# Forming the attention output y one row tile later relative to the scores

### Which function is being tuned?

```python
xf = x.reshape(b, c, n)                       # b = 32, c = 256, n = 32 * 32
g_x = conv1x1(xf, Wg, bg).transpose(0, 2, 1)  # 128 channels
theta_x = conv1x1(xf, Wth, bth).transpose(0, 2, 1)
phi_x = conv1x1(xf, Wph, bph)
f = jnp.einsum('bnc,bcm->bnm', theta_x, phi_x)
f_div_C = jax.nn.softmax(f, axis=-1)
y = jnp.einsum('bnm,bmc->bnc', f_div_C, g_x)
wy = conv1x1(y.transpose(0, 2, 1), Ww, bw)
z = batchnorm(wy) * gamma + beta + x
...
a = sign(z)
out = batchnorm(conv3x3(a, alpha * sign(w))) * gamma1 + beta1 + z
```

### What was edited?

The quarter tables are shifted. The first half of a quarter is now issued at odd tiles and the second at even ones: quarter 0 at tiles 5 and 6 instead of 4 and 5, and so on. ScalarE's move of a quarter comes two tiles later than before, at the same tile positions but for the quarter before (quarter 0 at tile 0 of the next image instead of tile 6). VectorE's and GpSimd's casts follow it, the store of an image's y moves from tile 6 to tile 7, and the early work on the last image is adjusted.

```diff
-        Y_EVAC = {0: (-1, 1), 2: (-1, 2), 4: (-1, 3), 6: (0, 0)}
-        Y_RUN = {0: (-1, 2), 2: (-1, 3), 4: (0, 0), 6: (0, 1)}
+        Y_EVAC = {0: (-1, 0), 2: (-1, 1), 4: (-1, 2), 6: (-1, 3)}
+        Y_RUN = {5: (0, 0, 0), 6: (0, 0, 1), 7: (0, 1, 0), 0: (-1, 1, 1),
+                 1: (-1, 2, 0), 2: (-1, 2, 1), 3: (-1, 3, 0), 4: (-1, 3, 1)}
...
-                    if t == 6 and in_batch(b - 1):
+                    if t == 7 and in_batch(b - 1):
...
-                    if isinstance(b, int) and (b, t) == (B - 1, NT - 1):
-                        continue
...
-                    if t == 7 and in_batch(b - 2):
+                    if t == 7 and in_batch(b - 2) and not (isinstance(b, int) and b == B - 1):
                         add_gram(b - 2)
...
-                    if isinstance(b, int) and (b, t) == (B, 2):
+                    if isinstance(b, int) and (b, t) == (B, 3):
                         y_gram(B - 2, B)
...
-                    db, q = Y_RUN[t - t % 2]
+                    db, q, second = Y_RUN[t]
                     if in_batch(b + db):
-                        y_part(b + db, (par + db) % 2, q, t % 2)
+                        y_part(b + db, (par + db) % 2, q, second)
```

### What did one profiled run look like?

How to read it: one execution, slowest core, us unless ns; L and a number is a source line. 1 busy time by engine, 2 the same in 40 slices (tenths; PEclk the granted TensorE clock), 3 DMA queues, 4 the chain that set the end, 5 groups by cost and what they waited for, 6 DMA issues and landing times.

```text
span 1495.7 us, 30749 instructions
## 1 busy us (share of the span) xinstructions
PE 1385.9 (93%) x9164; PEld 825.0 (55%) x9164; DVE 1322.7 (88%) x2204; ACT 1190.0 (80%) x1757; POOL 437.8 (29%) x394
## 2 busy tenths in 40 slices
PE   6999999999999999999999998989999999999920
PEld 2666666666666666666666665654444444444410
DVE  5888899889988998899889998878888888999976
ACT  5888888888888888888888876756777776888866
POOL 4444345434543454345434544210000000000000
PEclk9999999999999999999999999999999999999965
DMA  6998998899888888898888899979999998677789
GB/s 195 193 201 205 212 217 203 210 211 217 203 209 212 217 203 210 212 216 203 209 211 216 203 229 200 210 180 317 334 331 321 331 330 295 222 254 260 260 313 388
DMA packets 654373, 357.55 MB, mean 239 GB/s; under 512 B 603520, under 2 KB 604416, under 8 KB 654080
## 3 DMA queue, kind: packets, MB, share of 16 engines
q1 hardware_dynamic: 654336, 357.10, 87.0%
HBM read 122.69 MB, written 83.89 MB: 138 GB/s over the span
## 4 chain that ended last, share of the span: by engine, by line
PE 85%; DVE 6%; DMA 3%; issue 2%; ACT 2%; SPq 0%; POOL 0%; DVEq 0%; ACTq 0%
PE psum L1203 22%; PE psum L1116 20%; PE psum L1027 14%; PE psum L1028 14%; PE psum L1029 14%; DMA out<-zb 2%; PE psum L1073 2%; DVE p L778 1%; DVE p L774 1%; DMA pT<-p 1%; ACT zb L647 1%; DVE zb L1018 1%; ACT p L543 0%; ACT raw L625 0%; DVE zb L937 0%
## 5 line engine op out<-in xcount | busy, mean ns | idle before, releaser
L774 DVE TENSOR_SCALAR_CACHE_REDUCE p<-psum 128x1024 f32<-128x1024 f32 x256 | 312.3, 1220 | 84.3 <-PE psum L1116 84.2
L1116 PE MATMUL psum<-tp 128*128 128x512 f16 x1536 | 375.1, 380 | 4.6 <-POOL tp L473 4.6
L778 DVE SCALAR_TENSOR_TENSOR p<-p,rden 128x1024 bf16<-128x1024 f32 x255 | 361.0, 1416 | 3.1 <-ACT p L543 2.6
L571 ACT ACTIVATE p<-psum,shift 128x1024 f32<-128x1024 f32 x256 | 284.7, 1112 | 92.3 <-DVE p L774 91.7
L543 ACT ACTIVATE p<-p,rden 128x1024 f16<-128x1024 f32 x256 | 293.9, 1148 | 70.3 <-DVE rden L757 69.0
L1027 PE MATMUL psum<-pT,g 128*128 128x256 f16 x1024 | 279.5, 273 | 23.3 <-issue 21.3
L1029 PE MATMUL psum<-pT,g 128*128 128x256 f16 x1024 | 279.6, 273 | 0.0
L1028 PE MATMUL psum<-pT,g 128*128 128x256 bf16 x1024 | 279.6, 273 | 0.0
L1116 PEld LDWEIGHTS psum<-tp 128*128 128x128 f16 x1536 | 147.9, 98 | 164.7 <-POOL tp L473 4.8
L489 POOL TENSOR_TENSOR y<-y 128x256 f16<-128x256 f32 x127 | 96.7, 761 | 448.5 <-DVE y L720 448.5
L481 POOL TENSOR_TENSOR x<-x 128x512 bf16<-128x512 f32 x126 | 193.9, 1539 | 23.5 <-ACT x L567 23.4
(11 more groups left out here) (151 smaller groups left out, 2277.0 us busy)
## 6 DMA issues: line engine op xcount, KB each, us to landing
xb<-x SPq DMA_DIRECT2D x32, 1024.0 KB, 8.7
z_scratch<-zb SPq DMA_DIRECT2D x32, 1024.0 KB, 10.7
out<-zb SPq DMA_DIRECT2D x64, 512.0 KB, 3.0
x<-x SPq DMA_DIRECT2D x31, 1024.0 KB, 5.8
xb<-z_scratch SPq DMA_DIRECT2D x44, 512.0 KB, 4.7
y_scratch<-y SPq DMA_DIRECT2D x32, 512.0 KB, 2.9
yb<-y_scratch SPq DMA_DIRECT2D x32, 512.0 KB, 5.8
words<-z_scratch SPq DMA_DIRECT2D x17, 512.0 KB, 5.5
```

What stands on the lines that cost most here:

```text
L571: eng.activation(p32[:, t % 2], S[t % 2].rearrange("p a n -> p (a n)"), ACT.Exp, bias=shift[:, t % 2:t % 2 + 1], scale=SCORE_F, accum_out= ...
L774: eng.tensor_scalar(p32[:, t % 2], S[t % 2].rearrange("p a n -> p (a n)"), -SCORE_F, None, ALU.mult, ALU.min, accum_out=shift[:, t % 2:t % ...
L778: eng.scalar_tensor_tensor(p16_lo[:, nt % RING], p32[:, nt % 2], rden[:, nt % 2:nt % 2 + 1], p16[:, nt % RING, 0], op0=ALU.mult, op1=ALU.s ...
L1116: last = eng.matmul(S[t % 2][:, h], tp16[:, par, 0, stat, rows], tp16[:, par, 1, mov, h * HALF:(h + 1) * HALF], start=(stat == 0 and mov = ...
```

### How long did it take before?

| What | Value |
|---|---|
| Time, median of three runs | 1493.81 us (1491.89 to 1498.42) |
| The profiled execution's own time / its span | 1497.46 us / 1495.7 us |
| TensorE (PE) busy | 1385.9 us, 93% |
| VectorE (DVE) busy | 1322.7 us, 88% |
| ScalarE (ACT) busy | 1190.0 us, 80% |
| GpSimd (POOL) busy | 437.8 us, 29% |
| Idle of TensorE just before the L1027 y matmuls | 23.3 us, of which 21.3 us without a recorded releaser |
| Eviction of y to `y32` (L552), one in the timeline | 0.46 us |

### What was predicted before the run?

The prediction took the attention stage as bound by TensorE, busy 99.08 of 100 us. It summed 4 us steady, 4 and 2 us in the last images, minus 1 us at the end: 9 us faster, 1485 us, between 1475 and 1497.

### What happened to the run time?

Change in run time: -1.1%.

The kernel after takes 1478.64 us (median of four runs, 1477.26 to 1480.61) against 1495.47 us for the kernel before in the same comparison: ratio 0.9892, 95% interval 0.9874 to 0.9910. That is 16.8 us less by the medians, where 9 had been forecast; the time lies inside the forecast range. The span of the profiled execution fell from 1495.7 to 1475.5 us. These 20.2 us are 3.4 more than the medians differ, because the profiled run of before was slower than its median and that of after faster (1497.46 and 1477.26 us).

The account below looks back on a forecast made before the run.

Parts of the forecast that it names:

- main step: Waits ahead of y groups in the last images, 3.38 and 1.78 us, were read as probability transposes not yet landed.
- The steady images: Steady part of the attention stage: 4 us counted as gain, its waits for transposes being short.
- the ceiling: Steady work: about 1 us idle per 100 us on TensorE, so reordering can return roughly 7 us at most.
- The last four images: Last images, where VectorE also prepares convolution weights: 4 us gained between 880 and 930 us, and 2 us after.
- One tile of slack: One more row tile, about 3.6 us, between transpose and y matmuls; said to cover both waits, 5.2 us.
- what follows: Last images: 2 us gained from the 1.78 us wait behind a 9.03 us transpose and waits from 960 to 985 us.
- The drain: Stage end: later store and transpose of y directly ahead of the last probability transpose, charged 1 us; leftover y matmuls hidden.
- The way to the other side: Y buffer refilled one tile after eviction: 0.1 us lost in 128 quarters, tail costing 3 us, gives 1510 us; slower 0.10.

### Why was the prediction right in direction and too small?

**The cause.** TensorE works in order and met its y matmuls before the transposed probabilities had landed; the scores and projections behind them had to wait too. One row tile more between transpose and use removes most of these waits: 28 waits of 18.3 us with no recorded releaser became four of 3.8 us, and each of the 28 had ended 0.06 us after a transpose landed. Two kernels that differed only in TensorE's order, all other engines following the same tables, took 1482.48 us with y one tile later and 1498.17 us with the old order. So TensorE's order alone is worth a ratio of 0.990, and the whole change measured 0.9892 (0.9874 to 0.9910). Moving, casting and storing y later with the old order gave 1.0024 (1.0014 to 1.0034) against the kernel before. That the two ratios come so close is partly luck: between the two kernels only 3.8 us lay in the 25 steady images, because there the wait had already gone with the later move and casts, against 8.85 us in the change itself. The prediction read these waits as transposes not yet landed; that was its main step, and it held. The sizes of its terms did not.

**The steady images: expected 4 us, traced 8.85 us.** The prediction took TensorE's idle time in a window, about 1 us in 100, as the ceiling (about 7 us), and counted part of it. That ceiling was too low. A steady image fell from 29.92 to 29.57 us, 1.2%, while the idle share had been 0.9% in the window that was read and 0.7% from 200 to 800 us (busy 596.03 of 600). The matmuls are pipelined and their ends are modelled, so a y group that started 0.39 us late showed as an idle time of 0.23 us. The Trainium skill, "Perfetto Trace Analysis", section "Identifying the Most-Contended Engine", says that matmul busy time is a poor measure of how near a kernel is to its limit, because matmuls are pipelined; this trace agrees: 99.08% busy still left 1.2% to be had. The steady loss sat at one y group per image, that of tile 6: with only this group delayed by 0.87 us, the Gram matmuls put ahead of it in the old kernel, the time fell to 1488.73 us, ratio 0.9962, and 5.3 us of that came in the steady images.

**The last four images: expected 6 us, traced 9.05 us.** The prediction capped the stretch from 880 to 930 us at 5 us, the idle time of VectorE, and counted 4. That was sound: VectorE's busy time rose from 44.99 to 49.49 us, and image 29, with the wait of 3.38 us, fell from 36.63 to 32.15 us. The clock came back with it: 0.93 to 1.00 in this window. One tile of slack was expected to cover the wait whole; 0.88 us of it is left, at a transpose that took 6.96 us to land. The term that was mis-sized is what follows, 2 us expected: images 30 and 31 gave 2.8 and 1.9 us up to the last row tile. The wait of 1.78 us there stands behind a transpose of 9.03 us, but that one had landed; the group waited for the transpose of the next row tile, which landed 0.06 us before its weights were loaded.

**The first three images: not counted, 4.6 us in the traces.** The y groups of images 0 and 2 waited as well, up to 1.4 us each. Image 0 fell from 28.00 to 26.27 us and image 2 from 32.13 to 29.84. For image 0 this is hardly chance: with only the Gram matmuls moved, an edit that acts from image 2 on, it took 27.99 us. For image 2 there is no second trace of the old order of work, and how much of its 2.3 us is from run to run is open. The 0.57 us ahead of the first tile can be chance, since the old kernel and the one with the Gram matmuls moved differ by 1.3 us there. The profiled executions lie 20.2 us apart by span, the medians 16.8.

**The drain: expected 1 us lost, traced 2.68 us.** The prediction named the right suspects, the later store and transpose of y, but the transpose does more than stand ahead of the last probability transpose: the Gram matmuls wait for it (2.15 us), and the rest of the stage lies behind them. With the store and that transpose one tile earlier, on a kernel with y one tile later and a drain of 17.91 us, the drain was 13.25 us and the time 1478.58 us instead of 1482.48. With the old order of TensorE and a later move and store the drain was 16.77 us, so it grew without the new order too. On the kernel after itself this edit was not run.

**The way to the other side did not come.** The prediction feared that a y buffer would be needed before its eviction, and put the margin before the change at 2.4 us. That was a misreading: the y group it took, at 447.06 us, writes the other buffer, and the freed one is refilled at 450.31 us. The margin was 5.67 us, and with one tile less it was 1.95 us at the place shown in the timeline. That was enough in the steady images: TensorE waited for the eviction twice in the whole stage, 2.3 us together, the longer one (2.14 us) in the drain.

**Left open.** The steady wait at tile 6 also vanished when TensorE kept its old order and only the move, casts and store were placed later (29.85 us an image, with smaller gaps elsewhere). There VectorE's pass ahead of the transpose of row tile 3 took 1.50 us instead of 2.14, and the transpose landed before the scores of tile 6 had ended. Why this pass was shorter is open.

### What carries over to other kernels?

When an engine that works in order reads something that a long chain of other engines and a DMA make, put the read one step later as soon as a few of its waits show, even at 99% busy: what stands behind a wait pays too, and the slack helps most where the other engines are slower. Size the gain by the period of the loop and by how late the matmuls start, not by the idle share of a pipelined engine. Look at what is shifted along with it at the end of the stage: here the drain grew by 2.7 us, and in a kernel close by a store and a transpose issued one tile earlier made it 4.7 us shorter.

### What had not been expected of the hardware

TensorE's clock fell to its lower level behind a single long wait in the kernel before. After 3.38 us without matmuls the y matmuls started 0.21 us apart instead of 0.11, the spacing of 1.2 GHz instead of 2.4, for some 5 us. From 905 to 910 us the granted clock was 0.55:

```profile
905.00:910.00 5.00, 3.61 (x15) 2.27 (x16) 3.66 (x6) 2.44 (x4) 0.03 (x1) 0.55 1.42 214
910.00:915.00 5.00, 5.00 (x25) 2.60 (x24) 1.59 (x3) 2.56 (x4) 0.00 (x0) 0.76 0.98 241
```

With the old order and y moved later the wait there was 4.25 us and the clock from 905 to 915 us 0.70. With y one tile later it was 1.00 in the same stretch. With the old order and only the Gram matmuls moved, a wait of 2.97 us at 898 us left the clock at 1.00 from 880 to 930 us.
